# One block for three stages: the channel stage on lent memory, its first batch placed in the last attention step

## The edit

The channel stage moves into the block of the other two. Its working tiles no longer have SBUF and PSUM of their own: they are cut out of an attention buffer (`xe0`), of a tile called `small` that the token stage's temporaries also use, and of the attention's PSUM tiles; `expand` and `coldT` stay separate. Every engine but GpSimd gets an `opening`: in the attention's 65th step (`PER * i + c == NSTEP`), at given slots, it runs the instructions that were the channel stage's steps 0 and 1, and the channel stage's loop starts at step 2. SyncE issues the opening's loads before it stores the last group. The opening's one square root uses another activation table than the attention's exponentials: the attention's table is loaded again right behind it. `dve_step` is cut into `dve_centre`, `dve_scale`, `dve_weighted`, `dve_choice` and `dve_cold` with the same instructions in the same order; `act_step`, `dve_step` and `pool_step` of the attention take `ahead` as `pe_step` does (GpSimd's never calls it).

```diff
-        zc, sq, std, rstd, n0, nT = (sb(n, [P, T // 2]) for n in ("zc", "sq", "std", "rstd", "n0", "nT"))
+        zc, sq, std, rstd = (hold["small"][:, k * (T // 2):(k + 1) * (T // 2)] for k in range(4))
+        n0, nT = (sb(n, [P, T // 2]) for n in ("n0", "nT"))
...
-        def pe_step(pe, i, c, tail):
+        def pe_step(pe, i, c, tail, ahead):
             for s in range(NU):
+                if PER * i + c == NSTEP:
+                    ahead(pe, s)
                 if PER * i + c == 0:
...
-        def attention_sync(sp):
+        def attention_sync(sp, ahead):
             sp.sem_inc(sem("o_stored"), 1)
-            for m in range(NSTEP + 2):
+            for m in range(NSTEP + 1):
+                if m == NSTEP:
+                    sp.wait_ge(sem("transposed"), (NSTEP - 1) * NT)
+                    sp.wait_ge(sem("o_stored"), 16 * G * HP * 3 + 1)
+                    alone(sp, sem)
+                    ahead(sp)
                 sp_step(sp, m // PER, m % PER)
             sp.wait_ge(sem("o_stored"), 16 * G * NSTEP + 1)
 
-        def attention_gpsimd(pool, tail):
...
+        def scanned(pe):
+            pe.wait_ge(sem("scan"), NSTEP * NU)
+
+        def left(dve):
+            dve.wait_ge(sem("transposed"), (NSTEP - 1) * NT)
...
         token, tail = token_part(c, nc, a, st, hold, early)
+        channel, opening = channel_part(c, nc, a, st, hold, out, scanned, left)
         with nc.Block() as block:
             @block.sync
             def _(sp):
                 token.sync(sp)
-                attention.sync(sp)
+                attention.sync(sp, opening.sync)
+                channel.sync(sp)
 
...
+def channel_part(c, nc, a, st, hold, out, scanned, left):
 
     ident = hold["ident"]
-    with ExitStack() as c:
-        sb = lambda n, s, d=F32: c.enter_context(nc.sbuf_tensor(n, s, d))
+    if True:
+        own = lambda n, s, d: c.enter_context(nc.sbuf_tensor(n, s, d))
+        taken = [0]
+
+        def lent(n):
+            lo = taken[0]
+            taken[0] = lo + n
+            return hold["xe0"][:, lo:lo + n]
         names = {}
 
         def sem(n):
@@ -1026,29 +1057,29 @@
         for name, width in CHANNEL:
             w[name] = hold["channel"][:, lo:lo + width]
             lo += width
-        expand = sb("expand", [P, E * HID], BF16)
-        os_ = sb("os", [P, H, NB, VW])
-        rden = sb("rden", [P, H, NB])
-        att = sb("att", [P, NH, 2, H, DK])
-        aT, h1T = sb("aT", [P, TH]), sb("h1T", [P, TH])
-        xc = [sb(f"xc{i}", [P, NB * D]) for i in range(2)]
-        sq = [sb(f"sq{i}", [P, NB * D]) for i in range(2)]
-        stat = [sb(f"stat{i}", [P, 4, NB]) for i in range(2)]
-        h2 = sb("h2", [P, NH, 2, D])
-        h2T = [sb(f"h2T{i}", [P, TH]) for i in range(2)]
-        best = sb("best", [P, 2, NB])
-        rank = sb("rank", [P, 2, NH, E])
-        hot = sb("hot", [P, NH, 2, D])
-        hotT = sb("hotT", [P, TH])
-        coldT = sb("coldT", [P, TH], BF16)
-        hid = sb("hid", [P, 2, T])
-        fT, gT = sb("fT", [P, TH]), sb("gT", [P, TH])
-        y = sb("y", [P, NH, 2, D])
-
-        hidden = [c.enter_context(nc.psum_tensor(f"c_hidden{i}", [P, T], F32)) for i in range(2)]
-        pieces = c.enter_context(nc.psum_tensor("c_pieces", [P, T], F32))
-        mixed = c.enter_context(nc.psum_tensor("c_mixed", [P, TH], F32))
-        experts = c.enter_context(nc.psum_tensor("c_experts", [P, TH], F32))
+        expand = own("expand", [P, E * HID], BF16)
+        coldT = own("coldT", [P, TH], BF16)
+        os_ = lent(H * NB * VW).rearrange("p (g n w) -> p g n w", g=H, n=NB)
+        rden = lent(H * NB).rearrange("p (g n) -> p g n", g=H)
+        att = lent(NB * D).rearrange("p (j h g d) -> p j h g d", j=NH, h=2, g=H)
+        aT, h1T = lent(TH), lent(TH)
+        xc = [lent(NB * D) for i in range(2)]
+        sq = [lent(NB * D) for i in range(2)]
+        stat = [lent(4 * NB).rearrange("p (k n) -> p k n", k=4) for i in range(2)]
+        h2 = lent(NB * D).rearrange("p (j h d) -> p j h d", j=NH, h=2)
+        h2T = [lent(TH) for i in range(2)]
+        best = lent(2 * NB).rearrange("p (k n) -> p k n", k=2)
+        rank = lent(NB * E).rearrange("p (h j e) -> p h j e", h=2, j=NH)
+        hot = lent(NB * D).rearrange("p (j h d) -> p j h d", j=NH, h=2)
+        hotT = lent(TH)
+        hid = hold["small"][:].rearrange("p (i t) -> p i t", i=2)
+        fT, gT = lent(TH), lent(TH)
+        y = lent(NB * D).rearrange("p (j h d) -> p j h d", j=NH, h=2)
+
+        hidden = [hold["wide0"], hold["wide2"]]
+        pieces = hold["wide1"]
+        mixed = hold["bank0"]
+        experts = hold["bank1"]
...
-            for s in range(B + 3):
+            for s in range(2, B + 3):
...
-        with nc.Block() as block:
-            @block.sync
-            def _(sp):
-                load_o(sp, 0)
-                load_h1(sp, 0)
-                sp.sem_inc(sem("stored"), 1)
-                steps(sp, sp_step)
-                sp.wait_ge(sem("stored"), 32 * B + 1)
-
-            @block.gpsimd
-            def _(pool):
-                steps(pool, pool_step)
-
-            @block.vector
-            def _(dve):
+        def opening_sync(sp):
+            load_o(sp, 0)
+            load_h1(sp, 0)
+            sp.sem_inc(sem("stored"), 1)
+            sp_step(sp, 0, None, None, None, 1)
+            sp_step(sp, 1, 0, None, None, 0)
+
+        def opening_vector(dve, s):
+            if s == 1:
+                left(dve)
                 dve.memset(hot[:], 0.0).then_inc(sem("hot_cleared"), 1)
                 dve.wait_ge(hold["channel_loaded"], 16)
                 dve.tensor_copy(expand[:], w["expand"]).then_inc(sem("expand"), 1)
+            if s == 2:
                 dve.wait_ge(sem("hot_cleared"), 1)
-                steps(dve, dve_step)
-
-            @block.scalar
-            def _(act):
-
-                act.preload_act_table_set("sqrt_and_others")
+                dve_weighted(dve, 0)
+            if s == 6:
+                dve_centre(dve, 0)
+            if s == 8:
+                dve_scale(dve, 0)
+            if s == 9:
+                dve_weighted(dve, 1)
+            if s == 12:
+                dve_choice(dve, 0)
+            if s == 15:
+                dve_cold(dve, 0)
+
+        def opening_scalar(act, s):
+            if s == 4:
                 act.wait_ge(hold["channel_loaded"], 16)
-                steps(act, act_step)
-
-            @block.tensor
-            def _(pe):
+                act.wait_ge(sem("aT_ps"), 1)
+                act.copy(aT[:], one).then_inc(sem("aT"), 1)
+            if s == 7:
+                act_std(act, 0, 0)
+                act.preload_act_table_set("natural_log_exp_and_others")
+            if s == 10:
+                act.wait_ge(sem("h2T_ps"), 1)
+                act.copy(h2T[0][:], one).then_inc(sem("h2T"), 1)
+            if s == 14:
+                act.wait_ge(sem("hotT_ps"), 1)
+                act.copy(hotT[:], one).then_inc(sem("hotT"), 1)
+
+        def opening_tensor(pe, s):
+            if s == 3:
+                scanned(pe)
                 pe.wait_ge(hold["channel_loaded"], 16)
-                pe.wait_ge(sem("expand"), 1)
-                pe.wait_ge(sem("hot_cleared"), 1)
-                steps(pe, pe_step)
+                pe_aT(pe, 0)
+            if s == 5:
+                pe_attended(pe, 0)
+            if s == 9:
+                pe_h2T(pe, 0)
+            if s == 11:
+                pe_logits(pe, 0, 0)
+            if s == 13:
+                pe_hotT(pe, 0)
+
+        def channel_sync(sp):
+            steps(sp, sp_step)
+            sp.wait_ge(sem("stored"), 32 * B + 1)
+
+        def channel_gpsimd(pool):
+            steps(pool, pool_step)
+
+        def channel_vector(dve):
+            steps(dve, dve_step)
+
+        def channel_scalar(act):
+            act.preload_act_table_set("sqrt_and_others")
+            steps(act, act_step)
+
+        def channel_tensor(pe):
+            pe.wait_ge(sem("expand"), 1)
+            steps(pe, pe_step)
+
+        return (Engines(channel_sync, channel_gpsimd, channel_vector, channel_scalar, channel_tensor),
+                Engines(opening_sync, None, opening_vector, opening_scalar, opening_tensor))
...
-        token_and_attention(nc, a, st, hold)
-        channel_phase(nc, a, st, hold, out)
+        stages(nc, a, st, hold, out)
```

More of the change, by code:

```diff
@@ L770, in pe_step, with act_step @@
                     pe_front(pe, front, v)
-        def act_step(act, i, c, tail):
+        def act_step(act, i, c, tail, ahead):
             for s in range(NU):
+                if PER * i + c == NSTEP:
+                    ahead(act, s)
                 if PER * i + c == 0:
@@ L806, in act_step, with dve_step @@
                                    bias=negmax[:, m.p, u:u + 1]).then_inc(sem("exp1"), 1)
-        def dve_step(dve, i, c, tail):
+        def dve_step(dve, i, c, tail, ahead):
             for s in range(NU):
+                if PER * i + c == NSTEP:
+                    ahead(dve, s)
```

(80 more changed lines are left out.)

## The computation

```python
h = _L0_tok_ref(x, ...)                                   # token stage
h = _layernorm(h + _L0_attn_ref(h, ...), axis=-1)         # attention, then residual and norm
h = _layernorm(h + _L0_ffn_ref(h, ...), axis=-1)          # channel stage

def _L0_ffn_ref(x, router_w, router_b, W1, b1, W2, b2):   # 32 experts, hidden width 16
    xf = x.reshape(-1, D)
    idx = jnp.argmax(xf @ router_w.T + router_b, axis=-1)
    h = jax.nn.relu(jnp.einsum('nd,ndh->nh', xf, jnp.take(W1, idx, axis=0)) + jnp.take(b1, idx, axis=0))
    out = jnp.einsum('nh,nhd->nd', h, jnp.take(W2, idx, axis=0)) + jnp.take(b2, idx, axis=0)
    return jax.nn.relu(out).reshape(x.shape)
```

## Where the time went without the edit

| | |
|---|---|
| median of 3 runs | 3864.97 us (3864.83 to 3872.72) |
| profiled execution, its own time | 3860.85 us |
| profiled execution, span | 3859.0 us |
| PE (TensorE matmul) busy | 3387.7 us, 88% |
| DVE (VectorE) busy | 3427.8 us, 89% |
| ACT (ScalarE) busy | 3158.8 us, 82% |
| POOL (GpSimd) busy | 2672.9 us, 69% |
| mean granted TensorE clock | 0.964 of full speed |

### Its profile

One profiled execution on the slowest core, in us unless ns is written; L12 is line 12 of the kernel. 1 busy time (PEld: TensorE's weight loads), 2 busy tenths in 40 slices (PEclk: granted clock), 3 DMA queues, 4 the chain that ended last, 5 costly groups with the idle time before them and its releaser, 6 DMA issues. The chain is left out here.

```text
span 3859.0 us, 85051 instructions
## 1 busy us (share of the span) xinstructions
PE 3387.7 (88%) x31424; PEld 1781.2 (46%) x31424; DVE 3427.8 (89%) x5924; ACT 3158.8 (82%) x4921; POOL 2672.9 (69%) x2616
## 2 busy tenths in 40 slices
PE   6888868889888889888889898988888988987898
PEld 2333324454445444444445444454445444554443
DVE  5677689999999999999999999999999999996676
ACT  1222259999999999999999999999999999997344
POOL 0111148888888888888888888888888888886000
PEclk9999979999999999999999999999999999999899
DMA  3222210000000000000000000000000000000121
GB/s 101 71 66 59 62 37 17 17 17 17 17 17 17 18 19 18 19 17 18 17 17 17 17 17 17 17 17 17 17 17 17 19 18 17 19 18 9 47 51 35
DMA packets 222299, 102.10 MB, mean 26 GB/s; under 512 B 174528, under 2 KB 191296, under 8 KB 221376
## 3 DMA queue, kind: packets, MB, share of 16 engines
q1 hardware_dynamic: 221888, 96.67, 10.3%
HBM read 66.22 MB, written 30.41 MB: 25 GB/s over the span
## 5 line engine op out<-in xcount | busy, mean ns | idle before, releaser
L875 POOL TENSOR_TENSOR xe<-xe,far 128x1024 f32<-128x1024 f32 (+15 forms) x1024 | 1321.6, 1291 | 321.3 <-DVE xe L850 302.7
L850 DVE TENSOR_TENSOR_SCAN xe<-wide,zero 128x1024 f32<-128x1024 f32 (+15 forms) x1024 | 1310.3, 1280 | 3.5 <-issue 0.2
L687 PE MATMUL wide<-ks,qs 96*64 96x512 bf16 (+7 forms) x6144 | 850.0, 338 | 317.2 <-DVE xe L850 138.0
L805 ACT ACTIVATE wide<-wide,negmax 128x1024 f32<-128x1024 f32 (+15 forms) x1024 | 769.4, 751 | 63.8 <-DVE negmax L841 58.2
L841 DVE TENSOR_REDUCE negmax<-wide 128x1 f32<-128x1024 f32 (+15 forms) x1024 | 735.7, 718 | 91.1 <-PE wide L689 86.7
L866 POOL TENSOR_SCALAR xe<-xe,max 128x1024 f32<-128x1024 f32 (+15 forms) x1024 | 737.3, 720 | 71.0 <-DVE max L822 70.6
L800 ACT ACTIVATE xe<-xe,rtot 128x1025 f32<-128x1025 f32 (+15 forms) x1024 | 753.4, 833 | 0.0
L822 DVE CUSTOM_DVE_ANT_0 xe<-xe,wide 128x1024 f32<-128x1024 f32 (+15 forms) x1024 | 725.2, 708 | 19.3 <-issue 4.0
L714 PE MATMUL bank<-pt,vals 128*18 128x128 f32 x9216 | 642.7, 284 | 0.2
L794 ACT ACTIVATE xe<-xe 128x1090 f32<-128x1090 f32 x512 | 604.9, 1181 | 0.0
L780 ACT ACTIVATE xe<-xe 128x1090 f32<-128x1090 f32 x512 | 600.6, 1173 | 0.0
(11 more groups left out here) (161 smaller groups left out, 3552.9 us busy)
## 6 DMA issues: line engine op xcount, KB each, us to landing
qs<-qk_parts SPq DMA_DIRECT2D x384, 48.0 KB
ks<-qk_parts SPq DMA_DIRECT2D x384, 48.0 KB
qk_parts<-part SPq DMA_DIRECT2D x96, 128.0 KB, 2.4
xe<-in_xT SPq DMA_DIRECT2D x32, 256.0 KB, 3.9
value_rows<-va SPq DMA_DIRECT2D x64, 72.0 KB, 1.7
vals<-value_rows SPq DMA_DIRECT2D x64, 72.0 KB, 1.8
attended_rows<-o SPq DMA_DIRECT2D x128, 36.0 KB
os<-attended_rows SPq DMA_DIRECT2D x32, 144.0 KB, 3.0
```

Source lines behind the costliest of these rows:

```text
L687: pe.matmul(dst[g * R:(g + 1) * R, lo:hi], qs[m.p][g][:, q:q + R], ks[m.p][g][:, lo:hi], start=True, stop=hi < w)
L805: act.activation(s1[u % 2][:, 0:WIDTH[u]], s1[u % 2][:, 0:WIDTH[u]], ACT.Exp, bias=negmax[:, m.p, u:u + 1]).then_inc(sem("exp1"), 1)
L850: dve.tensor_tensor_scan(behind(m, u)[:, ::-1], s1[u % 2][:, 0:WIDTH[u]][:, ::-1], zero[:, 0:1].to_broadcast([P, WIDTH[u]]), 0.0, ALU.add, ...
L875: pool.tensor_tensor(span(m, u), span(m, u), far[:, m.s, T - WIDTH[u]:T], ALU.mult).then_inc(sem("far"), 1)
```

## Measured

The edit saved 0.62% of the run time.

The changed kernel takes 3842.45 us, the median of 4 runs (3835.17 to 3847.77), against 3865.67 us for the kernel before, measured beside it: ratio 0.9938, 95% interval 0.9920 to 0.9956. That is 23.2 us less. The profiled execution took 3835.17 us with a span of 3833.4 us; PE is busy for 3383.8 us (88%), DVE for 3427.7 (89%), ACT for 3161.3 (82%), POOL for 2674.0 (70%). The same work is done, so the shares hardly move.

The account below looks back on a forecast made before the run. It took waiting between engines, not one full engine, to bound the changed stretch. 33.9 us leaving, less 11 coming back, plus 1 in step 2, is 24: 3864.97 less 24 gives 3841 us, between 3835 and 3850.

Parts of the forecast that it names:

- What leaves the path: Between the attention's last TensorE work and step 2: TensorE opens step 2 once drained, so 33.9 us go.
- What comes back: In the attention's drain: the chain's work moved there makes it longer, 11 us in sum.
- the chain's matmuls: On TensorE in the drain: 9.35 us of matmuls at clock 0.50 become some 5 us at 1.00.
- The clock: TensorE in the drain: the added matmuls were priced at the drain's granted clock of 1.00, with no loss put.
- The first part on VectorE: In the drain, where VectorE is busy 6.72 of 8.00 us: clearing, cast and first division are paid, 2.5 us.
- The holds: In the drain: centring and scaling hold up units behind them in program order; ScalarE gets two table loads; 3.5 us.
- Step 2: Channel stage, first transposes to those of step 3: 18.14 us from half clock; a warm TensorE takes off 1 us.
- The way to end slower: Tiles sharing PSUM and SBUF stretch each of 17 remaining steps by 2 us, 34 us in all: 3875 us; slower 0.02.
- TensorE has no room in the drain: Last 21.50 us of the drain: TensorE is busy for 19.45, so added work passes through nearly whole.

## Review

### Why the prediction was right, and where its make-up was not

The main cause of the measured outcome: 33.9 us ahead of the channel stage's step 2 left the path. They held the exchange of blocks and the first batch's chain, and TensorE had nothing else to do in them. The chain went into the drain, the attention's last step in which no new units enter, and made it 11 to 12 us longer. In the profiles 33.86 us went, 11.16 us came back, and the step behind became 1.37 us shorter. The kernel went from 3865.67 to 3842.45 us, 23.2 us less, and measured again it had a ratio of 0.9942 to the kernel before.

- What leaves the path. The prediction said that TensorE would open step 2, the first that the change leaves in place, as soon as it had drained, and 33.9 us would go. It opens at 3564.24 us, before the attention's last copy ends at 3564.67. The two halves of the change were measured apart. With one block but the chain behind the drain, step 2 opened 20.83 us after the last copy instead of 33.60: the merge and the early loads are worth 12.8 us there. With the chain in the drain but the second block kept, 10.88 us lay between the last copy and step 2, and none in the changed kernel. The ratios to the kernel before were 0.9971, 0.9960 and, with both, 0.9938.
- What comes back. The prediction put 11 us; from the end of the last 512-wide scan to step 2 or to the last TensorE work of the drain it was 24.24 us before and 35.40 after, 11.16 more, and 36.18, 11.94 more, when measured again. The sum holds, but its terms do not, and that they meet it is luck. The prediction added 5 us for the chain's matmuls at the drain's full clock, 2.5 us for VectorE's first part and 3.5 us for holds. Measured, TensorE was busy for 8.80 us more, not 5, and idle for 2.36 us more, not 6 (8.57 and 3.37 when measured again).
- The clock. This is the step that failed: the drain did not keep its clock of 1.00, for which the prediction put nothing. There were two stretches at 0.50 (1.2 GHz), 5.60 and 3.30 us long, in which TensorE was busy throughout; the first set in during a wait of 1.86 us for VectorE, the second 1.5 us behind a wait of 1.34 us. At full clock such work would take down to half the time, so up to 4.4 of the 11 us are the clock, an estimate from these stretches. The rest of the 8.80 us, 4.4 us or more, agrees with the 5 us for the matmuls. The Trainium skill ("TensorE: Matmul & The Clock Gate", Part 1) says that a gate sets the clock by how busy the engine has been, at half or full rate; the trace agrees, with 0.50 in those stretches and 1.00 further on.
- The first part on VectorE. The prediction put 2.5 us for a clearing, a cast and the first division. The clearing and the cast run before the scan's end; the division and the products take 1.73 us ahead of a unit's weighting, and the first wait of TensorE, 1.86 us, ends with that weighting.
- The holds. The prediction put 3.5 us for work that stands in program order ahead of the drain's own, and named the centring, the scaling and ScalarE's two table loads. The centring is one: it stands ahead of a unit's weighting, and TensorE waits 1.34 us for that. The scaling is none: the weighting behind it waits another 1.51 us for TensorE. The table loads cost nothing in this order: with the square root computed from logarithm and exponential, the stretch from the start of the centring to step 2 took 21.54 us in a single run, with the loads 21.51. With the chain started later, TensorE did wait 1.66 us for an exponential behind them.
- A wait that it had not named. VectorE's first division waits for the load of the attended rows. In the changed kernel's first profile that load took 8.9 us from issue to landing, where 3.0 us is the median of such loads, and was just in time; in its second profile VectorE waited 1.19 us for it, and TensorE idled 2.87 us behind that. It is issued 1.3 us after the store of the group before, on the same queue; whether that store is what delays it was not tried.
- Step 2. The prediction gave it 1 us for a warm TensorE; it went from 18.14 to 16.77 us, 1.37 less. With either half of the change undone it took 18.77 and 18.93 us, at mean clocks of 0.87.
- The way to end slower, by shared memory that stretches all later steps, did not occur: from step 3 to the end it is 251.8 us before and 252.4 after.

That TensorE has no room in the drain, as the prediction said, is shown by a kernel that ran the chain's 32 projection matmuls twice: the stretch to step 2 grew by 3.86 us, 3.10 us of busy time and 0.76 us of idle time, and a later load explains the latter. What one wait or one half-clock stretch is worth can't be read off by itself: when the chain was started one or two slots later the first wait went and the drain stood 5.2 us ahead at that point, but the total became 0.8 us longer (36.95 against 36.18 us), with waits of 1.01, 1.66 and 2.42 us and 6.6 us at half clock in other places.

### What to carry to other kernels

A serial chain at the head of a stage is worth hiding in the drain of the stage before, even where TensorE is 90% busy there: here 34 us went and 11 came back, while merging the blocks without the interleaving brought only 12.8. Price what goes into the drain with the waits that it sets off and the clock that they can cost, not by its busy time at full clock alone: here waits of 1 to 3 us were followed by 3 to 8 us at half clock. Not all were: one of 1.66 us was followed by full clock. And before moving a piece to cure one wait, look at what stands behind it in the same engine's order, on every engine; the wait cured at the head came back at three other places.

### What was unexpected of the hardware

- An exchange of blocks took 9.7 us in the kernel before and 10.7 us (from 3590.45 to the table load at 3601.14) where it was put back, with no engine busy beyond the end of the last copies. The store of the last group is part of it: its packets end at about 3558.2 us in the kernel before, 7.0 us ahead of the first instruction of the next block, and 7.9 us ahead of it where the exchange was put back.
- The ScalarE instruction behind a table load starts 0.01 to 0.02 us after its end (3545.20 + 1.28, then 3546.49), and the load itself starts 0.02 us after the activation before it. The Trainium skill ("ScalarE: Activation LUTs", What ACT_TABLE_LOAD costs) gives 1283 ns for the load, which the trace shows, and a drain of about 1380 ns beside it, which it does not: two switches, with the square root, took 2.9 us of ScalarE in all. The measurement decides here.
- A load in two transfers of 144 KB, whose like lands in 3.0 us by the median, took 8.9 us when it was issued 1.3 us after a store in two transfers of 36 KB, and 9.9 to 10.8 us in four other profiles with the same order. Why is not shown.
